# Sliding-window attention in a fused layer: a third of P transposed by transfers, and new seams around it

## The edit

Of the nine tiles of P in a step, three (columns 768 to 1152) are transposed by a transfer from SBUF to SBUF, issued by SyncE as soon as P is scaled, and six by TensorE into one bank. These six are copied whole, by VectorE in even steps and by ScalarE in odd ones. P times V runs eight steps behind instead of four; P has eight buffers instead of three, its transpose nine instead of two, and the result of PV two banks instead of one. V1 to V3, Q and the residual tiles are read back in smaller pieces, issued by ScalarE between its steps.

The seams: `role` is read at the start of TensorE's program instead of ahead of the branch; the four splits for the K tables have a buffer each and no longer wait for the sums between them; the cosine and sine tables come in four slices among the first four spills of V1; and the weight block of V1 (block 9) is loaded six groups later.

```diff
+PVLAG, NP, NPT = 8, 8, 9
+V_BACK_AT = {2 + 4 * i: (i // 4, i % 4) for i in range(12)}
+Q_BACK_AT = {44 + 4 * i: 8 + 2 * i for i in range(4)}
+X_BACK_AT = {76: 0, 84: 1, 108: 2, 116: 3}
...
-    k_hl = [stg[:, 2048 + 512 * i:2048 + 512 * (i + 1)] for i in range(4)]
+    k_hl = ([tmp[:, 512 * i:512 * (i + 1)] for i in range(2)] + [sq.bitcast(BF16)[:, 1024 + 512 * i:1536 + 512 * i] for i in range(2)]
+            + [stg[:, 2048 + 512 * i:2048 + 512 * (i + 1)] for i in range(4)])
...
+    prob_at = [RW[:, 1280 + 1152 * i:1280 + 1152 * (i + 1)] for i in range(7)] + [RW[:, 13952:15104]]
+    pT_at = ([stg[:, 1152 * i:1152 * (i + 1)] for i in range(3)] + [RW[:, 15104:16256]]
+             + [RA[:, 16384 + 1152 * i:16384 + 1152 * (i + 1)] for i in range(5)])
...
     def prob(n):
-        if n % 3 == 2:
-            return sqb[:, 0:1152]
-        return RW[:, 13952 + 1152 * (n % 3):13952 + 1152 * (n % 3 + 1)]
+        return prob_at[n % NP]
+
     def pT(n):
-        return stg[:, 1152 * (n % 2):1152 * (n % 2 + 1)]
+        return pT_at[n % NPT]
...
+    def evac_by_act(n):
+        return n % 2 == 1
+
+    def evac_count(n):
+
+        return (n + 2) // 2, (n + 1) // 2
...
-            e.dma_start(out=k_rawc, in_=cos_d).then_inc(ktab_in[0], 16)
-            e.dma_start(out=k_raws, in_=sin_d).then_inc(ktab_in[1], 16)
             for g in range(V1, V3):
                 c, t = 1 + (g - V1) // 16, g % 16
+                if g < V1 + 4:
+                    s = slice(512 * t, 512 * (t + 1))
+                    e.dma_start(out=k_rawc[:, s], in_=cos_d[:, s]).then_inc(ktab_in[t], 16)
+                    e.dma_start(out=k_raws[:, s], in_=sin_d[:, s]).then_inc(ktab_in[t], 16)
                 e.wait_ge(pj_free, g + 1)
                 e.dma_start(out=vhbm[c][:, 512 * t:512 * (t + 1)], in_=vstg(g)).then_inc(v_spill[g % 4], 16)

             e.wait_ge(k_rope, 32)
...
-            for i in range(4):
-                e.wait_ge(v0_spill[i], 16 * 4)
-                e.wait_ge(v_spill[i], 16 * 8)
-            for c in range(3):
-                e.dma_start(out=RA[:, VBASE[c]:VBASE[c] + 8192], in_=vhbm[c]).then_inc(v_back[c], 16)
-            for j in (4, 5):
-                e.dma_start(out=x2(j, 0, 2048), in_=x_d[1024 + 128 * j:1152 + 128 * j, :]).then_inc(xr_in[j], 16)
-            e.wait_ge(pv_mm, 32)
-            e.dma_start(out=rows(RC, 16384, 8192, 1024, 8, 1024),
-                        in_=bass.AP(qhbm.tensor, 8 * 131072, [[1024, 128], [131072, 8], [1, 1024]])).then_inc(q_back[1], 16)
-            for c, j0 in ((0, 0), (1, 2), (2, 6)):
-                e.wait_ge(pv_mm, 64 + 32 * c)
-                for j in (j0, j0 + 1):
-                    e.dma_start(out=x2(j, 0, 2048), in_=x_d[1024 + 128 * j:1152 + 128 * j, :]).then_inc(xr_in[j], 16)
+
+            for n in range(NSTEP):
+                e.wait_ge(p_out, n + 1)
+                if n >= NPT:
+                    e.wait_ge(pv_mm, n - NPT + 1)
+                e.dma_start_transpose(out=pT(n)[:, 768:1152].rearrange("p (l q) -> p l q", q=128),
+                                      in_=prob(n)[:, 768:1152]).then_inc(p_T[n % NPT], 16)
+            e.wait_ge(pv_mm, NSTEP)
...
                 if b >= 2:
-                    e.wait_ge(pj_mm, BLOCKS[b - 2][2])
+                    e.wait_ge(pj_mm, BLOCKS[b - 2][2] + (6 if b == 9 else 0))
                 for k in range(4):
                     e.dma_start(out=wslot(b)[:, 2048 * k:2048 * (k + 1)],
                                 in_=wqkv_d[c][:, 2048 * k:2048 * (k + 1)]).then_inc(w_in[b % 2][k], 16)
...
+
+            e.wait_ge(c_in[4], 16)
+            has_halo = e.value_load(role[0:1, 0:1])
...
-                        sum_rows(2 + g, k_hl[2 * (g % 2):2 * (g % 2) + 2])
+                        sum_rows(2 + g, k_hl[2 * g:2 * g + 2])
...
-                for i in range(NSTEP + 4):
+                for i in range(NSTEP + PVLAG):
                     if i + 1 < NSTEP:
                         e.wait_ge(s_max, i + 1)
                         s_last(i + 1, halo)
-                    n = i - 4
+                    n = i - PVLAG
                     if 0 <= n:
                         p, j = divmod(n, NQ)
                         h = HEADS[p]
-                        e.wait_ge(t5_out, n + 1)
-                        e.wait_ge(t6_out, n + 1)
+                        nv, na = evac_count(n)
+                        e.wait_ge(tv_out, nv)
+                        if na:
+                            e.wait_ge(ta_out, na)
+                        e.wait_ge(p_T[n % NPT], 16 * (n // NPT + 1))
                         if n in (32, 64, 96):
-                            e.wait_ge(v_back[n // 32 - 1], 16)
-                        if n % 4 == 0 and n >= 4:
-                            e.wait_ge(o_out, n // 4)
+                            e.wait_ge(v_back[n // 32 - 1], 64)
+                        if n % 4 == 0 and n >= 8:
+                            e.wait_ge(o_out, n // 4 - 1)
+                        o = 3072 + 512 * (n // 4 % 2) + 128 * (n % 4)
                         for l in range(9):
-                            m = e.matmul(ps[:, 3584 + 128 * (n % 4):3584 + 128 * (n % 4 + 1)], vtile(h, j + l),
+                            m = e.matmul(ps[:, o:o + 128], vtile(h, j + l),
                                          pT(n)[:, 128 * l:128 * (l + 1)], start=(l == 0), stop=(l == 8))
                         m.then_inc(pv_mm, 1)
                     if i + 2 < NSTEP:
@@ -539,16 +556,14 @@
                     n = i - 2
                     if 0 <= n < NSTEP:
                         e.wait_ge(p_out, n + 1)
-                        for l in range(9):
-                            if l == 0 and n >= 1:
-                                e.wait_ge(t5_out, n)
-                            if l == 5 and n >= 1:
-                                e.wait_ge(t6_out, n)
-                            o = 5120 + 128 * l if l < 5 else 6144 + 128 * (l - 5)
-                            m = e.transpose(psb[:, o:o + 128], prob(n)[:, 128 * l:128 * (l + 1)], ident[:])
-                            if l == 4:
-                                m.then_inc(t5_pe, 1)
-                        m.then_inc(t6_pe, 1)
+                        if n >= 1:
+                            nv, na = evac_count(n - 1)
+                            e.wait_ge(tv_out, nv)
+                            if na:
+                                e.wait_ge(ta_out, na)
+                        for l in range(6):
+                            m = e.transpose(psb[:, 5120 + 128 * l:5248 + 128 * l], prob(n)[:, 128 * l:128 * (l + 1)], ident[:])
+                        m.then_inc(t_pe, 1)
                     if NSTEP <= i < NSTEP + 3:
                         c = i - NSTEP
@@ -558,9 +573,7 @@
                             e.wait_ge(o_out, 29)
                         wo_part(c, 0, NH - 1)
-            e.wait_ge(c_in[4], 16)
-            r = e.value_load(role[0:1, 0:1])
-            with e.If(r == 0):
+            with e.If(has_halo == 0):
                 attention(False)
             with e.Else():
                 attention(True)
...
-            for i in range(NSTEP + 4):
+            def x_load(j):
+                e.dma_start(out=x2(j, 0, 2048), in_=x_d[1024 + 128 * j:1152 + 128 * j, :]).then_inc(xr_in[j], 16)
+
+            for i in range(4):
+                e.wait_ge(v0_spill[i], 16 * 4)
+                e.wait_ge(v_spill[i], 16 * 8)
+            for i in range(NSTEP + PVLAG + 2):
                 n = i - 3
-                if 0 <= n < NSTEP:
-                    e.wait_ge(t6_pe, n + 1)
-                    if n >= 2:
-                        e.wait_ge(pv_mm, n - 1)
-                    e.copy(pT(n)[:, 640:1152], bankb(6, 512)).then_inc(t6_out, 1)
+                if 0 <= n < NSTEP and evac_by_act(n):
+                    e.wait_ge(t_pe, n + 1)
+                    if n >= NPT:
+                        e.wait_ge(pv_mm, n - NPT + 1)
+                    e.copy(pT(n)[:, 0:768], bankb(5, 768)).then_inc(ta_out, 1)
                 if i < NSTEP:
                     e.wait_ge(s_max, i + 1)
-                    if i >= 3:
-                        e.wait_ge(t6_pe, i - 2)
+                    if i >= NP:
+                        m = i - NP
+                        e.wait_ge(t_pe, m + 1)
+                        e.wait_ge(p_T[m % NPT], 16 * (m // NPT + 1))
                     if i >= 4:
                         e.wait_ge(p_rcp, i - 3)
                     e.activation(out=prob(i), in_=sm(i), func=AF.Exp, scale=-1.0, bias=negm[:, i % 4:i % 4 + 1],
                                  accum_out=rowsum[:, i % 4:i % 4 + 1]).then_inc(p_exp, 1)
-                if i >= 7 and i % 4 == 3:
-                    qd = (i - 7) // 4
-                    p = qd // 2
-                    e.wait_ge(pv_mm, 4 * qd + 4)
-                    e.copy(qT(p, 512 * (qd % 2), 512), bank(7)).then_inc(o_out, 1)
+                n = i - PVLAG - 1
+                if n >= 0 and n % 4 == 3:
+                    qd = n // 4
```

(69 more changed lines are left out.)

## The computation

```python
def attn(x, Wqkv, q_norm_w, k_norm_w, Wo):          # 16 heads of 128, window 1024
    q, k, v = jnp.split(x @ Wqkv, 3, axis=-1)
    q, k = rope(heads(rmsnorm(q, q_norm_w))), rope(heads(rmsnorm(k, k_norm_w)))
    mask = (q_idx >= k_idx) & (q_idx - k_idx <= 1023)
    scores = jnp.where(mask, einsum('bqhd,bkhd->bhqk', q, k) / sqrt(128), -inf)
    o = einsum('bhqk,bkhd->bqhd', softmax(scores), heads(v))
    return o.reshape(b, s, h) @ Wo

def ffn(x, weight, rram_variation):                 # thresholds to {-s, 0, s}
    return einsum('bsd,od->bso', ternary(x, 0.33, 0.5), ternary(weight, 0.2, 0.6) + rram_variation)

x = x + attn(layernorm(x), Wqkv, q_norm_w, k_norm_w, Wo)
x = x + ffn(layernorm(x), weight, rram_variation)
```

## Where the time went without the edit

| what | value |
|---|---|
| time, median of 3 runs (range) | 1136.26 us (1133.03 to 1139.68) |
| the profiled execution | 1135.08 us, span 1133.5 us on core 2, cores 1116.1 to 1133.5 us |
| PE busy | 1043.8 us (92%), 6806 instructions |
| VectorE (DVE) busy | 740.0 us (65%) |
| ScalarE (ACT) busy | 467.7 us (41%) |
| GpSimd (POOL) busy | 199.7 us (18%) |
| DMA | 141.25 MB in packets, mean 125 GB/s |
| chain that ended last | PE 74%, DMA 9%, issue 7%, DVE 5%, ACT 4% |

### Profiler output for the unedited kernel

The page is one execution under the profiler, slowest core; times in us unless marked ns, Lnnn a source line. Parts: engine busy times, 40 slices in busy tenths (PEclk is TensorE's granted clock), DMA queues, the critical chain, the costliest instruction groups (busy, mean ns, idle before and its releaser), DMA issues.

```text
span 1133.5 us, 20636 instructions; the slowest of 8 cores (1116.1 to 1133.5 us)
## 1 busy us (share of the span) xinstructions
PE 1043.8 (92%) x6806; PEld 556.2 (49%) x6924; DVE 740.0 (65%) x1286; ACT 467.7 (41%) x753; POOL 199.7 (18%) x212
## 2 busy tenths in 40 slices
PE   1898999999999979799999599998998899999998
PEld 1453444444444434344444366666666644444443
DVE  2882444578888748278882499999999656663111
ACT  2783333333333313121111499999999711110000
POOL 0011000000000000000000266666666500000000
PEclk9998999999999989999999699999999999999999
DMA  8988689845767797806101800514225260006221
GB/s 188 298 281 167 137 184 195 170 93 144 210 160 202 192 221 200 186 33 117 38 22 38 269 31 2 131 21 113 40 91 98 39 223 1 1 1 214 77 81 75
DMA packets 39883, 141.25 MB, mean 125 GB/s; under 512 B 4962, under 2 KB 9058, under 8 KB 35554
## 3 DMA queue, kind: packets, MB, share of 16 engines
q1 hardware_dynamic: 29794, 104.23, 28.7%
q0 software_dynamic: 9984, 35.66, 19.4%
HBM read 147.21 MB, written 26.21 MB: 153 GB/s over the span
## 4 chain that ended last, share of the span: by engine, by line
PE 74%; DMA 9%; issue 7%; DVE 5%; ACT 4%; DVEq 0%; POOL 0%; ACTq 0%; SPq 0%; POOLq 0%
PE ps L414 26%; PE ps L405 16%; PE ps L606 10%; PE ps L510 10%; DMA RW<-wqkv 4%; PE ps L534 4%; DVE RW L860 3%; PE ps L481 3%; PE ps L548 3%; DMA RC<-rrT 2%; DMA vhbm<-stg 2%; ACT RW L703 1%; ACT RC L709 1%; PE ps L484 1%; PE ps L436 1%
## 5 line engine op out<-in xcount | busy, mean ns | idle before, releaser
L414 PE MATMUL ps<-RA,RW 128*128 128x512 bf16 x1505 | 335.2, 382 | 12.2 <-ACT sq L672 6.4
L414 PEld LDWEIGHTS ps<-RA,RW 128*128 128x128 bf16 x1536 | 151.1, 98 | 195.8 <-issue 17.7
L405 PE MATMUL ps<-RW,RA 128*128 128x512 bf16 x1001 | 225.3, 383 | 1.2
L860 DVE TENSOR_SCALAR_CACHE_REDUCE RW<-ps 128x1152 f32<-128x1152 f32 x128 | 173.3, 1354 | 41.4 <-PE ps L484 34.4
L405 PEld LDWEIGHTS ps<-RW,RA 128*128 128x128 bf16 x1024 | 100.5, 99 | 120.0 <-issue 4.8
L375 POOL TENSOR_SCALAR RW<-RW,rinv 128x1152 bf16<-128x1152 bf16 x86 | 105.2, 1223 | 186.1 <-DVE rinv L874 185.4
L481 PE MATMUL ps<-RB,RC 128*128 128x512 bf16 (+1 forms) x343 | 100.1, 328 | 27.3 <-DVE RW L860 10.6
L510 PE MATMUL ps<-RB,RC 128*128 128x512 bf16 x499 | 110.6, 379 | 0.7
L703 ACT ACTIVATE RW<-RW,negm 128x1152 bf16<-128x1152 f32 x86 | 108.6, 1262 | 0.0
L802 DVE TENSOR_TENSOR ps<-ps,sq 128x512 f32<-128x512 f32 x90 | 62.6, 697 | 65.0 <-ACT sq L672 64.9
L356 POOL DMA_DIRECT2D RW<-wqkv x48 | 25.9, 559 | 389.4 <-PE ps L414 321.4
(11 more groups left out here) (86 smaller groups left out, 1171.9 us busy)
## 6 DMA issues: line engine op xcount, KB each, us to landing
RW<-wqkv POOLq DMA_DIRECT2D x48, 512.0 KB, 14.8
RB<-x_all SPq DMA_DIRECT2D x16, 1024.0 KB, 6.8
RB<-wfT SPq DMA_DIRECT2D x24, 512.0 KB, 5.3
RB<-rrT SPq DMA_DIRECT2D x24, 512.0 KB, 7.3
ffhbm<-stg SPq DMA_DIRECT2D x16, 512.0 KB, 7.2
RA<-x_all SPq DMA_DIRECT2D x8, 1024.0 KB, 8.4
RB<-wo POOLq DMA_DIRECT2D x16, 512.0 KB, 5.5
y<-sq SPq DMA_DIRECT2D x32, 256.0 KB, 2.2
```

The source lines that it names most:

```text
L405: m = e.matmul(bank(g % 3), xlnT(d, 128 * t, 128), wslot(b)[:, 512 * d:512 * (d + 1)], start=(d == 0), stop=(d == 15))
L414: m = e.matmul(bank(g % 3), wslot(b)[:, 512 * d + 128 * hh:512 * d + 128 * (hh + 1)], xlnT(d, tok, 512), start=(d == 0), stop=(d == 15))
L860: e.tensor_scalar(out=sm(i), in0=scores(i), scalar1=-1.0, scalar2=None, op0=ALU.mult, op1=ALU.min, accum_out=negm[:, i % 4:i % 4 + 1]).the ...
```

## Timing with the edit

The kernel now needs 2.0% more time.

The kernel became slower: 1164.55 us against 1137.07 us, ratio 1.0205 (95% interval 1.0147 to 1.0263). The forecast was 1119 us, 1102 to 1146. In some executions of these kernels one die ran at a lower clock (in one of the changed kernel, of 1206.38 us, at 0.93 to 0.94 against 0.98 to 0.99); the medians count these, while the ratios and the times given one by one leave them out. The three other executions of the changed kernel took 1153.31 to 1167.3 us.

The account below looks back on a forecast made before the run. The prediction took the VectorE loop to set the attention step. Gains of 3 (attention), 6, 6 and 2 (seams) less 2 (tail) made 15 us, plus some 2 from TensorE's clock: 1119 us, range 1102 to 1146.

Parts of the forecast that it names:

- The transposing transfers cost nothing in the sum: In attention: the sum 3 + 6 + 6 + 2 - 2 had no term for the 128 transposing transfers, which no row priced.
- the strongest way to the other side: In attention: 128 transposing transfers, issued in order at 2.4 us each, set the step; kernel near 1171 us; no chance given.
- The VectorE loop sets the attention step: In steady attention: VectorE sets the 1.99 us step; copying only every second step gains 0 to 5 us, say 3.
- a floor of 1.92: Attention step without the copy: the last score tile, sharing a PSUM bank, keeps it at 1.92 us or more.
- the signal from that tile to VectorE: In the attention step: from the last score tile's end to the next reduction, estimated at 0.13 us.
- A longer PV lag costs 2 us at the tail: At the tail: P times V running more steps behind costs about 2 us.
- The seams gain 14 us: Around attention: 6 us ahead of it, 6 at the K tables and 2 in the K projection gained.
- 6 ahead of attention: Ahead of attention: reading the role early and spreading loads cuts TensorE's 9.7 us issue wait to 3 to 4 us.
- 6 at the K tables: At the K tables: own buffers and sliced tables take 6 us from TensorE's waits of 4.3 and 3.1 us.
- 2 in the K projection: In the K projection: delaying weight loads that collide with feed-forward loads gains 2 us of a 6.4 us wait.
- the 17 in the sum: Whole kernel: 3 + 6 + 6 + 2 - 2 = 15 us gained, plus some 2 from the TensorE clock.
- a TensorE clock less often lowered: On TensorE: its clock being lowered less often gains some 2 us, added to the sum of 15.

## Afterwards

### Why the prediction was wrong

The main cause of the slower kernel is that the 128 transposing transfers run on the same 16 DMA engines as the loads of Wo and of the residual tiles, and late in attention fall so far behind that TensorE and ScalarE stand still: on the slowest core TensorE waited 25.6 us for transposed tiles in two waits, and its 127 steps from the first to the last reduction took 295.3 us instead of 257.7. With the transposing transfers taken out (a third of P then isn't transposed) the changed kernel took 1127.8 us, 9 us less than the kernel before; with plain copies of the same blocks in their place, which leave out the transposition, 1132.7 us; with the Wo loads cut to a sixteenth and the transfers left in, 1132.4 and 1134.0 us. The changed kernel itself took 1164.6.

Point by point:

- *The transposing transfers cost nothing in the sum; only at 2.4 us each, one behind the other, would they set the step.* This is the step that failed. The prediction named the transfers as the strongest way to the other side, but as a constant rate in steady state, and its sum has no term for them. Alone they are fast enough: an issue takes 1.17 us of a step of 2 us, and a transfer lands in 2.3 us. What wasn't worked out is what the loads that already run in attention make of them. In a quiet stretch a packet of a transfer took 18 ns of a DMA engine (18.7% of 16 engines in 15 us, over 2496 packets); in the stall it took 175 ns (80.4% in 38 us, over 2794), waiting behind other packets included, since the shares of the three queues add up to 132% there. The 384 packets of one transfer then sum to 67 us of packet time instead of 7, and the transfers take a median of 34.5 us to land, where the order of work leaves them six steps, some 12 us. The profile before held the warning: the Wo loads already took 54% of the DMA engines between 850 and 870 us on core 1. That the transfers had a queue of their own was no protection: SyncE's, GpSimd's and ScalarE's queues all delivered late in the stall. The Trainium skill states in "DMA: Bandwidth & Descriptors", section "Issuing engines are not separate DMA queues", that transfers of all issuing engines run on the same 16 DMA engines and interleave; the trace agrees, with the 34.5, 34.0 and 34.0 us of the three queues in one stretch. The 1171 us that the prediction gave for its other side lie near the 1164.6 measured by luck: it meant 0.4 us more in each of 128 steps, and what came were a few long stalls late in attention.

- *The VectorE loop sets the attention step, so fewer copies gain little: 3 us.* The mechanism was right. Without the transfers a step that has no copy took 1.97 us (the prediction had a floor of 1.92) and VectorE waited 0.54 us of it for the last score tile, which is computed only once the scores before it in its bank are read; the signal from that tile to VectorE, put at 0.13 us without a row, took 0.20 by the trace (756.02 to 756.22 us on core 1 of the changed kernel). A step with a copy took 1.98 or 2.07 us (the prediction had 2.07). From first to last reduction core 1 took 256.9 us instead of 257.7, a gain of under 1 us. The 3 us didn't come out of the prediction's own figures: 1.92 and 2.07 average 1.995 us, against its 1.99 before. Busy time would have promised more, since VectorE loses 27 and ScalarE 13 us of it (739.7 and 467.6 us before on core 1, 712.9 and 454.4 without the transfers).

- *A longer PV lag costs 2 us at the tail.* About 1 us: on core 1 all from the last reduction on took 239.6 us instead of 238.5. Not foreseen were 4 us in the steps themselves. They are there with transposing transfers, with plain copies and with a single tile (260.9 to 261.0 us on core 1), and absent without the transfers (256.9). In the kernel with plain copies TensorE shows 7.0 us of issue time in 38 places ahead of P times V on core 1, without transfers 1.0 us in 5. The steps with a copy are 0.1 us longer with the transfers (2.07 and 2.17 us in turn, 1.98 and 2.07 without), since the copy waits longer for TensorE's transposes. So the 4 us come with having a transfer to wait for, not with its kind; that the added semaphore wait is what delays TensorE is the likeliest reading, but nothing was run that separates it.

- *The seams gain 14 us (6 ahead of attention, 6 at the K tables, 2 in the K projection).* Mis-sized. Put into the kernel before without the new attention (the role read early, own buffers for the K splits, tables in slices, one weight block later), they gained 2.6 us (ratio 0.9977). TensorE's waits there were shortened a little and moved: the mean over the cores went from 4.9 to 3.4 us at the K tables and from 4.1 to 4.8 in the projections of Q and K. Reading the role early did nothing visible for the wait ahead of attention (7.6 to 10.2 us with it on seven cores, 7.7 to 10.9 before); it fell to about 5 us only in the kernels that also read V back in pieces instead of issuing 8 MB of loads at that point. The prediction counted these pieces into its 6, but they weren't tried alone. With all of the change but the transfers, the kernel gained 9.4 us of the 17 in the sum. What of this a TensorE clock less often lowered gave, put at 2 us, wasn't separated. At the start of attention it gave next to nothing: on core 1 the granted clock fell to 0.50 (1.2 GHz) while TensorE stood still there, and the first 11 to 12 us of attention ran at it in both kernels (635 to 647 us before, 629 to 641 after).

So the loop that sets the step was right, the seams were put too high, and the outcome was decided by what the sum left out: how the transfers fare on DMA engines that loads already use.

### What to carry to other kernels

When a transfer is put into a chain that computes, price it in the worst stretch of loads that it will meet, not alone: add up the shares of all queues there, and look at its form as well as its bytes (the same 96 KB a step did no harm as plain copies; whether it is the number of packets that matters was not separated). Moving work from a busy engine pays only if that engine's busy time, and not a wait in a loop between two engines, sets the step; the loop is seen in the timeline as one engine waiting a fixed time for the other in every step. And a stall that differs from core to core costs its worst case, since the slowest core is the time.

### What was not expected of the hardware

The times of packets in the shared engines did not just add up. With plain copies of 96 KB a step beside the Wo loads and residual tiles, the DMA engines of core 1 moved 200 GB/s in all from 850 to 870 us (4.01 MB in 20 us). With transposing transfers of the same 96 KB it was 153 GB/s in that stretch of the changed kernel (3.06 MB; its attention began 12 us later, so the loads in the two stretches aren't quite the same) and then 69 GB/s from 870 to 908 us, at shares that add up to more than the engines' whole time; a transposing packet took ten times its quiet time there, its waiting included. A single issue on SyncE, 1.17 us otherwise, took up to 18.2 us in the stall; whether that is cause or effect is not shown. Why, and why the 127 steps of some cores lose 34 us by it (295.3 against 260.9) and those of others 3, stays open. What is shown is that it takes both the transposing form and the loads (the Wo loads above all: without them no stall was left, without the residual tiles waits of up to 8.0 us were), and that a third of the transposed volume is all but harmless.
